# Attention on eight cores: two steps' products with V together every second slot

## What was changed

In slots up to attended step 60, a product slot comes only every second slot and multiplies the two steps before it by V, one behind the other; the last three steps stay single. The search product of a head is issued before its score. The probabilities have three buffers, and the wait of the exponentials follows them. Both rings of PSUM banks stay at three. Once the search is over, `do_jobs` comes behind the fourth head.

```diff
--- before.py
+++ after.py
@@ -57,6 +57,7 @@
 NUNITS = ALL // UNIT
 HSTEPS = UNITS * KT
 LEAD = 11
+PROB_BUFS = 3
 SLOTS = ALL + LEAD
 SHARED = HG * QT
 MAXIMA = tuple((u, 0, QT, UNIT * u) for u in range(NUNITS))
@@ -90,6 +91,16 @@
 def attended(slot):
 
     return slot - LEAD if slot >= LEAD else None
+
+
+def products_in(slot):
+
+    a = attended(slot)
+    if not a:
+        return ()
+    if a > ALL - HG:
+        return (a - 1,)
+    return () if a % 2 else (a - 2, a - 1)
 
 
 def searched(t):
@@ -223,7 +234,7 @@
         k_rest, q_rest, q_all = first[:, 2 * N:3 * N], first[:, 3 * N:3 * N + HALF], first[:, 3 * N + HALF:4 * N]
         parts_all = sb("parts_all", [P, 2, PARTS, N], BF16)
         parts = parts_all[0:C]
-        probs = sb("probs", [P, 2, HG, HALF])
+        probs = sb("probs", [P, PROB_BUFS, HG, HALF])
         acc_sb = [sb(f"acc_sb{i}", [P, HALF]) for i in range(HALVES)]
         den = [sb(f"den{i}", [P, HALF]) for i in range(HALVES)]
         lc = [sb(f"lc{i}", [P, DW]) for i in range(HALVES)]
@@ -231,7 +242,7 @@
         den_rows = sb("den_rows", [P, QT * P])
         on = [sb(f"on{i}", [P, HALF]) for i in range(HALVES)]
         q_later = on[1][0:C]
-        raise_by = probs[:].rearrange("p t h n -> p (t h) n")
+        raise_by = probs[:, 0:2].rearrange("p t h n -> p (t h) n")
         MR = HG * QT
         hm = [sb(f"hm{i}", [P, HG, QT, HALVES]) for i in range(2)]
         negm = [sb(f"negm{i}", [P, MR]) for i in range(2)]
@@ -805,7 +816,7 @@
                     b, half, g = unit(u)
                     queries = tiles * P
                     several = QT // tiles
-                    todo = {1: (0,), 2: (1,), 3: (2, 3)}[part] if several == QT else (0,) if part == (2 if a < LATE // HG else 3) else ()
+                    todo = {1: (0,), 2: (1,), 3: (2, 3)}[part] if several == QT else (0,) if part == (2 if a < LATE // HG - 1 else 3) else ()
                     if part == 1:
                         if a % STEPS == 0:
                             pe.wait_ge(misc_out, number["v", b, 1] + 1)
@@ -819,7 +830,7 @@
                         kt = (a - first) * several + n
                         for j in range(HG):
                             mm = pe.matmul(ps[VW * j:VW * (j + 1), ACC, tile * P:tile * P + queries],
-                                           V[b][:, kt, HG * g + j, :], probs[:, a % 2, j, n * queries:(n + 1) * queries],
+                                           V[b][:, kt, HG * g + j, :], probs[:, a % PROB_BUFS, j, n * queries:(n + 1) * queries],
                                            start=a % HSTEPS == 0 and n == 0, stop=a % HSTEPS == HSTEPS - 1)
                         if n == several - 1:
                             mm.then_inc(pv_done, 1)
@@ -849,13 +860,14 @@
                         pe.wait_ge(second_out, len(SECOND_BANKS) - 1)
                         pe.wait_ge(key_ones, ONES_IN)
                     for j in range(HG):
+                        if slot < ALL:
+                            score_m(slot, j)
                         if a is not None:
                             score_t(a, j)
-                        if slot < ALL:
-                            score_m(slot, j)
-                        if a and j:
-                            prob_v(a - 1, j)
-                        if j == 2:
+                        if j:
+                            for step in products_in(slot):
+                                prob_v(step, j)
+                        if j == (2 if slot < ALL else HG - 1):
                             do_jobs(slot)
                     for i in SECOND.get(slot, ()):
                         project_second(i)
@@ -1057,16 +1069,16 @@
                         if a is not None and a < ALL:
                             if j == 0:
 
-                                wait(act, pv_done, a - 1)
+                                wait(act, pv_done, a - PROB_BUFS + 1)
                             if a == 0 and j == 0:
 
                                 act.wait_ge(max_done, SHARED)
                             act.wait_ge(st_ready, HG * a + j + 1)
-                            nc.scalar.activation(probs[:, a % 2, j, :], ps[:, SCORE_BANKS[HG * a + j], :], ACT.Exp,
+                            nc.scalar.activation(probs[:, a % PROB_BUFS, j, :], ps[:, SCORE_BANKS[HG * a + j], :], ACT.Exp,
                                                  scale=SCALE).then_inc(exp_done, 1)
-                        if j == 2:
-                            if a and a % HSTEPS == 0:
-                                copy_acc(a // HSTEPS - 1)
+                        if j == 2 and a and a % HSTEPS == 0:
+                            copy_acc(a // HSTEPS - 1)
+                        if j == (2 if slot < ALL else HG - 1):
                             do_jobs(slot)
                     if slot == UNIT:
                         act.wait_ge(gn_out, 2)
```

## The computation

```python
x = x + _L0_conv_ref(_gn(x), w_qkv, w_proj, b_proj)
x = x + _L1_conv_ref(_gn(x), gate_w, gate_b, w1, b1, w2, b2)   # mixture of 4 experts, top 2

# _L0_conv_ref: x is (16, 96, 32, 32), so n = 1024 positions, 8 heads of 12
qkv = jnp.einsum('bnc,oc->bno', xt, w_qkv)
attn = jnp.einsum('bhnd,bhmd->bhnm', q, k) * SCALE
attn = jax.nn.softmax(attn, axis=-1)
out = jnp.einsum('bhnm,bhmd->bhnd', attn, v)
out = jnp.einsum('bnc,oc->bno', out, w_proj) + b_proj
```

## The kernel as it stood

| | before |
|---|---|
| time, median of three | 267.7 us |
| time of the profiled execution | 267.31 us |
| its span on the slowest core | 265.5 us |
| TensorE (PE) busy | 249.5 us, 94% |
| VectorE (DVE) busy | 192.2 us, 72% |
| ScalarE (ACT) busy | 166.5 us, 63% |
| chain that ended last, TensorE's share | 84% |
| of it product with V (L821), score (L779), search (L797) | 24%, 23%, 19% |
| granted TensorE clock, mean of the slowest core | 0.971 |

### Its profile

One profiled execution on the slowest core, in us unless ns is written; L12 is line 12 of the kernel. 1 busy time (PEld: TensorE's weight loads), 2 busy tenths in 40 slices (PEclk: granted clock), 3 DMA queues, 4 the chain that ended last, 5 costly groups with the idle time before them and its releaser, 6 DMA issues.

```text
span 265.5 us, 3794 instructions; the slowest of 8 cores (263.7 to 265.5 us)
## 1 busy us (share of the span) xinstructions
PE 249.5 (94%) x1308; PEld 87.3 (33%) x1308; DVE 192.2 (72%) x407; ACT 166.5 (63%) x334; POOL 50.6 (19%) x66
## 2 busy tenths in 40 slices
PE   5899289999999999999999999999999999999992
PEld 1344123332334323332232233223224232256451
DVE  3749275989877888879898887989895352637752
ACT  2598124777677786767678776776778767702520
POOL 6180059606700200400020040002003100001100
PEclk9999858999999999999999999999999999999798
DMA  6343653401481261100000010000001000000102
GB/s 158 74 64 76 177 144 95 133 2 57 132 207 54 69 180 27 44 1 2 0 2 5 2 41 0 2 0 3 6 0 43 4 0 0 0 2 0 59 5 68
DMA packets 8795, 12.88 MB, mean 48 GB/s; under 512 B 3696, under 2 KB 5712, under 8 KB 8408
## 3 DMA queue, kind: packets, MB, share of 16 engines
q1 hardware_dynamic: 8336, 12.43, 17.9%
q10 hardware_dynamic: 432, 0.12, 0.3%
HBM read 8.72 MB, written 3.00 MB: 44 GB/s over the span
## 4 chain that ended last, share of the span: by engine, by line
PE 84%; SPq 5%; DMA 4%; DVE 2%; issue 2%; ACT 1%; ACTq 0%; DVEq 0%
PE ps L821 24%; PE ps L779 23%; PE ps L797 19%; PE ps L735 4%; PE ps L885 3%; SPq L386 2%; DMA Ks<-k_first_scratch 2%; PE ps L701 2%; PE ps L654 2%; DMA place<-in_ident 2%; PE ps L712 2%; PE ps L668 1%; SPq L404 1%; PE ps L694 1%; PE ps L642 1%
## 5 line engine op out<-in xcount | busy, mean ns | idle before, releaser
L1348 DVE TENSOR_REDUCE hm<-ps 128x1 f32<-128x512 f32 x224 | 139.6, 683 | 28.7 <-PE ps L797 28.5
L1065 ACT ACTIVATE probs<-ps 128x512 f32<-128x512 f32 x256 | 132.7, 600 | 40.2 <-PE ps L779 40.1
L779 PE MATMUL ps<-Qs,Ks 111*128 111x512 bf16 x256 | 93.8, 381 | 0.4 <-ACT probs L1065 0.4
L797 PE MATMUL ps<-Ks,Qs 108*128 108x512 bf16 x224 | 86.4, 389 | 6.1 <-issue 5.8
L821 PE MATMUL ps<-probs,V 128*32 128x512 f32 x512 | 68.2, 605 | 0.0
L779 PEld LDWEIGHTS ps<-Qs,Ks 111*128 111x128 bf16 x256 | 24.4, 98 | 67.6 <-ACT probs L1065 44.8
L1465 POOL TENSOR_TENSOR mparts<-mts,ones 16x128 bf16<-16x128 f32 x16 | 6.2, 390 | 147.8 <-ACT mts L974 147.1
L797 PEld LDWEIGHTS ps<-Ks,Qs 108*128 108x128 bf16 x224 | 21.9, 98 | 36.0 <-DVE hm L1348 15.9
L821 PEld LDWEIGHTS ps<-probs,V 128*32 128x32 f32 x512 | 10.1, 108 | 24.2 <-ACT probs L1065 22.9
L1198 DVE CUSTOM_DVE_ANT_0 probs<-ps,probs 128x512 f32<-128x512 f32 x16 | 10.2, 688 | 3.8 <-ACT probs L1020 2.3
L1233 DVE TENSOR_SCALAR parts_all<-ps,b_sb 128x512 f32<-128x512 f32 x6 | 4.5, 751 | 9.8 <-PE ps L701 9.8
(11 more groups left out here) (127 smaller groups left out, 182.9 us busy)
## 6 DMA issues: line engine op xcount, KB each, us to landing
Qs<-q_scratch SPq DMA_DIRECT2D x18, 144.0 KB
Ks<-k_scratch SPq DMA_DIRECT2D x6, 288.0 KB
Ks<-k_first_scratch SPq DMA_DIRECT2D x4, 288.0 KB
Qs<-q_first_scratch SPq DMA_DIRECT2D x6, 144.0 KB
q_scratch<-parts_all SPq DMA_DIRECT2D x3, 288.0 KB, 8.1
X<-in_x SPq DMA_DIRECT2D x4, 192.0 KB, 4.1
den<-r_scratch SPq DMA_DIRECT2D x3, 256.0 KB
Ks<-parts_all SPq DMA_DIRECT2D x8, 72.0 KB
```

Source lines behind the costliest of these rows:

```text
L779: mm = pe.matmul(ps[:, bank, n * queries:(n + 1) * queries], Ks[0:ROWS, b, g, j, kt * P:(kt + 1) * P], Qs[0:ROWS, b, half, g, j, tile * P: ...
L797: pe.matmul(ps[:, MXB + m % ROT, :], Qs[0:PAIRS, b, half, g, h, qt * P:(qt + 1) * P], Ks[0:PAIRS, b, g, h, kh * HALF:(kh + 1) * HALF], sta ...
L1065: nc.scalar.activation(probs[:, a % 2, j, :], ps[:, SCORE_BANKS[HG * a + j], :], ACT.Exp, scale=SCALE).then_inc(exp_done, 1)
L1348: nc.vector.tensor_reduce(hm[u % 2][:, h, qt, kh:kh + 1], ps[:, MXB + n % ROT, :], AX.X, ALU.max).then_inc(max_done, 1)
```

## On the chip

Slower: a run takes 2.9% more time than it did.

The changed kernel took 276.04 us (median of four runs, 274.72 to 276.86) against 268.24 us of the kernel before on the same chip. The ratio is 1.0286, with a 95% interval of 1.0244 to 1.0327. It is slower, by 7.8 us; forecast were 272.7 us, with a range of 269.3 to 278.0 us.

The account below looks back on a forecast made before the run. Bound by VectorE's restart and a three-bank ring: 0.4 + 0.68 + 4 x 0.60 + 0.05 + 0.22 + 0.31 + 1.90 = 5.96 us a pair, 0.12 to 0.26 us more over 26 pairs, giving 272.7 us, range 269.3 to 278.0.

Parts of the forecast that it names:

- TensorE sets the time before the change, at 2.85 us a slot: Attention steady state before the change: 1.54 us of matmul starts + 0.31 to the product + 1.00 held = 2.85 us.
- A run of two products saves one entry and one exit: Products with V: a pair takes 1.00 + 0.90 = 1.90 us; TensorE alone then needs 5.51 us per pair, against 5.70.
- The doubled form is bound by VectorE's restart and a ring of three, at 5.96 us a pair: Search slots: eight tiles through three banks, VectorE starting anew after the products; 5.96 us a pair against 5.84 average, 5.70 undisturbed.
- the third probability buffer and ScalarE set nothing: Search slots: ScalarE, at about 0.5 us an exponential, sets nothing; the third buffer only makes the order possible.
- The price for the kernel, 3.1 to 6.8 us and 5.0 us as the likeliest: Whole kernel: 0.12 to 0.26 us more per pair over 26 pairs, 3.1 to 6.8 us slower.
- the lower end: Low end of the price: 5.96 us a pair against 5.84 us on average, 0.12 us over 26 pairs, 3.1 us.
- the upper end: High end of the price: 5.96 us a pair against 5.70 us undisturbed, 0.26 us over 26 pairs, 6.8 us.
- the stretch behind the search: Slots after the search ends: claimed to be paced by ScalarE and to stay as they were.
- The strongest way to the other side: Search slots: products shorter than summed or jobs hidden in new waits; pair about 5.6 us, kernel 262 us; chance faster 0.10.

## Afterwards

### Why the prediction was right, and where its size was off

The main cause is this. With two steps' products with V together, TensorE must hand VectorE eight search tiles between two runs of products instead of four, and the ring holds three. VectorE runs dry behind each run of products, idle for 1.09 us, and TensorE then waits for the reductions. A pair of slots takes 5.96 us instead of 5.70 us, and the stretch from the first pair of products to the last slot with a search takes 155.14 us instead of 148.34 us: 6.8 us, of 7.4 us between the spans of the two traces and 7.8 us between the median times. All eight cores show these 6.8 us alike. Two runs show it from both sides. With the doubling alone undone the kernel took 269.69 us, ratio 1.000 to the kernel before. With the doubling kept and each reduction cut to half of its columns it took 261.26 us, ratio 0.961, and the pair 5.45 us, while the same cut in the kernel before gave only ratio 0.992.

**TensorE sets the time before the change, at 2.85 us a slot: right.** With each reduction cut from 0.683 to 0.423 us the slot of the kernel before stayed at 2.84 to 2.85 us and the kernel fell by only 0.8%.

**A run of two products saves one entry and one exit: right.** Two products cost 1.86 us together and 1.00 us each alone. TensorE alone was put at 5.51 us a pair; with VectorE out of the way it measured 5.45 us. This saving of 0.25 us a pair is real, and in that kernel it made the stretch with the search 5.8 us shorter than with single products. The Trainium skill, page "TensorEngine Tiling (Array Packing)", section "Key Properties", says that changing the tiling mode drains TensorE. The trace agrees with that: from a full-width matmul to the four-heads-side-by-side product 0.31 us pass instead of 0.22 us, and the way back costs about 0.1 us more than the product itself. The type of the operands changes from bf16 to f32 at the same place, and no run here separates the two.

**The doubled form is bound by VectorE's restart and a ring of three, at 5.96 us a pair: right, and its exact size partly by luck.** The restart took 0.43 us (0.4 forecast), the fifth reduction ended 0.68 + 4 x 0.60 us later, then 0.06 us to the eighth search product, 0.22 to its score, 0.32 to the products and 1.86 for them (1.90 forecast). The restart was put 0.03 us too short and the products 0.04 us too long, and the two errors cancel. With the search product made to wait for one reduction more, which leaves the search two banks, the pair became 6.55 us, one reduction more. That the third probability buffer and ScalarE set nothing was right too: with single products, the new order and all three buffers the kernel took as long as before, and with VectorE relieved the pair fell to what TensorE needs. The Trainium skill, page "VectorE: DVE Perf Modes", section "The perf-mode tier table (the rule you actually need)", lists the reduction at the plain rate only, whatever the operand. The traces agree: 256 fewer of 512 columns saved 0.26 us. That is about 1 ns a column.

**The price for the kernel, 3.1 to 6.8 us and 5.0 us as the likeliest: too small.** Two terms of the sum failed.

The first is the lower end. It compared 5.96 us, a pair without other work, with 5.84 us, an average of the kernel before that held other work and came from 90 to 150 us only. That amounts to saying that the small products of other stages vanish in the new waits. In sum they do not. Over the stretch with the search the average pair was 5.93 us before and 6.21 us after, 0.23 and 0.25 us above the undisturbed one. Only the upper end, 0.26 us for every pair, compared like with like: there are 25 pairs, 25 times 0.26 is 6.5 us, against 6.8 measured. Even this holds only in sum, as the next paragraphs show.

Where such a job stands decides what it costs. Half of the V projection of the second image (about 1 us of TensorE) stood in a slot without products, where search products wait anyway, and made a pair 6.31 us, 0.35 us more than undisturbed. In the kernel before the same work made two slots 6.65 us, 0.95 us more than undisturbed. Here the changed kernel does hide most of it. The starts of the products, first in the kernel before (two slots), then in the changed kernel (one pair):

```profile
68.47 1.06 PE L821 MATMUL ps<-probs,V 128*32 128x512 f32 x8
71.31 1.07 PE L821 MATMUL ps<-probs,V 128*32 128x512 f32 x8
75.12 1.06 PE L821 MATMUL ps<-probs,V 128*32 128x512 f32 x8
```

```profile
70.91 1.92 PE L832 MATMUL ps<-probs,V 128*32 128x512 f32 x16
77.22 1.92 PE L832 MATMUL ps<-probs,V 128*32 128x512 f32 x16
```

The other half, right behind a run of products where VectorE has nothing to do, made a pair 7.14 us, 1.18 us more. Some 0.22 us of that belong to a small product for the maxima in the same pair, which costs as much in a pair where it stands alone. In the kernel before the same jobs cost 1.05 us. The output projection behind the products, with its 0.68 us addition on VectorE between the first and the second reduction, made a pair 7.61 us, 1.65 us more; two slots of the kernel before paid 1.05 us for the same work (6.75 against 5.70 us):

```profile
120.41 1.92 PE L832 MATMUL ps<-probs,V 128*32 128x512 f32 x16
128.02 1.92 PE L832 MATMUL ps<-probs,V 128*32 128x512 f32 x16
```

The last three pairs of the stretch, which hold small normalisation steps, were about 1.2 us above undisturbed ones before and 0.1 us after. So the sum of all such jobs came out nearly equal by luck.

The second is the stretch behind the search, which was said to stay. It grew by 0.84 us. With the products single again it was still 0.70 us longer than before, so the doubling is not the main cause there. Slots with two of the small products that moved behind the fourth head took 2.92 us instead of 2.83 us, which points at that part of the edit; no run undid it alone.

**The strongest way to the other side, 262 us through shorter products or hidden jobs: did not come.** Two products took 1.86 us against 1.90 us summed, and the jobs hid in part only. The time of about 262 us does exist, but for another reason: it is what the change gives when VectorE is relieved (261.26 us).

### What to carry to other kernels

When one engine's work is gathered into longer runs, count what its consumer can live on meanwhile: if the ring is too short for the run and the restart behind it, the fixed cost saved per run comes back as waits. Here it came back with a ring of three. With two banks both forms ran at VectorE's pace and the penalty was gone, and no run had a longer ring. Compare the undisturbed cycle of both forms with each other, and put jobs of other stages on both sides or on neither. A consumer that is 87% busy in the stretch looks as if it had slack, but with three banks and the longer runs of products it was the next limit, at 5.96 us a pair against 5.70 us before.

### What the runs showed of the hardware

TensorE's busy time doesn't show these waits. In the stretch with the search the changed kernel's TensorE counts as busy for 153.75 of 155.14 us, though nearly half of its search products were held up. A record of 0.38 us stands behind a start every 0.22 us, so a wait shorter than the overlap leaves no gap. The waits appear in the distance between starts. The idle time of the weight loads shows them too (71.7 us ended by reductions) but does not measure them: with single products and the search product issued first it was 51.2 us, against 15.9 us in the kernel before, at the same kernel time. What counts is how many search products start as soon as a reduction frees their bank, within 0.1 us: 92 of 200 in the stretch of the changed kernel, 10 of 204 in the kernel before and 9 of 204 with single products in the new order.

The wait between a reduction's end and a search product that had waited for it was short and steady: about 0.06 us in every kernel in which search products waited. That is why sums over single steps met the undisturbed cycle within 0.01 us with three banks and within 0.03 us with two.
